# Overlapping the preparation and the transitions of a four-network graph kernel

**Trace summary.** How to read it: one execution, slowest core, us unless ns; L and a number is a source line. 1 busy time by engine, 2 the same in 40 slices (tenths; PEclk the granted TensorE clock), 3 DMA queues, 4 the chain that set the end, 5 groups by cost and what they waited for, 6 DMA issues and landing times.

```text
span 8471.0 us, 149167 instructions
## 1 busy us (share of the span) xinstructions
PE 6718.8 (79%) x53013; PEld 4571.6 (54%) x53013; DVE 6622.0 (78%) x10347; ACT 2174.4 (26%) x3078; POOL 5801.5 (68%) x5403
## 2 busy tenths in 40 slices
PE   0499699799889979997999588757758888888882
PEld 0366599566656656665666377656643333333330
DVE  4644388599879978996999466435549999999998
ACT  0266100344344424443444100000001111111110
POOL 1377577677677757775777377757767777777771
PEclk9999799799989989998999676667769999999996
DMA  3255222233233323332333122111113444444443
GB/s 130 71 159 157 62 69 66 72 100 100 79 91 100 100 70 99 100 100 70 100 100 100 43 53 53 43 36 30 30 21 137 168 160 176 173 159 172 176 164 111
DMA packets 374993, 846.52 MB, mean 100 GB/s; under 512 B 184683, under 2 KB 290431, under 8 KB 337716
## 3 DMA queue, kind: packets, MB, share of 16 engines
q1 hardware_dynamic: 199569, 726.00, 23.9%
q0 software_dynamic: 170800, 65.55, 6.8%
q10 hardware_dynamic: 4464, 52.82, 1.5%
HBM read 387.54 MB, written 456.18 MB: 100 GB/s over the span
## 4 chain that ended last, share of the span: by engine, by line
issue 34%; DVE 33%; POOL 22%; DMA 5%; PE 4%; DVEq 1%; SPq 0%; ACT 0%; POOLq 0%
POOL arena L675 19%; DVE arena L1545 7%; DVE arena L1706 4%; DVE arena L1735 4%; DVE arena L1538 3%; POOL arena L688 3%; DVE arena L1749 3%; PE ps L961 2%; DVE arena L1726 2%; DVE arena L1580 2%; DVE arena L1446 1%; DMA arena<-dst_rows,arena 1%; DVE arena L1453 1%; DVE arena L1695 1%; DMA arena<-table,index 1%
## 5 line engine op out<-in xcount | busy, mean ns | idle before, releaser
L675 POOL DMA_INDIRECT arena<-table,index x3007 | 2975.3, 989 | 1167.6 <-issue 832.1
L961 PE MATMUL ps<-arena 128*128 128x80 bf16 (+1 forms) x37200 | 2070.7, 218 | 238.1 <-DVE arena L1420 130.8
L961 PEld LDWEIGHTS ps<-arena 128*128 128x128 bf16 x37200 | 1976.5, 103 | 434.1 <-issue 240.1
L1000 PE MATMUL ps<-kW3s,arena 128*128 128x256 f32 x6448 | 1832.4, 407 | 0.0
L707 POOL DMA_INDIRECT arena<-table,index x806 | 1421.0, 1763 | 294.5 <-issue 248.8
L1545 DVE TENSOR_REDUCE arena<-arena 128x32 f32<-128x512 f32 x1612 | 1610.8, 1005 | 0.0
L1000 PEld LDWEIGHTS ps<-kW3s,arena 128*128 128x128 f32 x6448 | 1097.3, 190 | 452.3 <-issue 367.4
L675 POOL DMA_INDIRECT arena<-rel,index x961 | 1010.9, 1052 | 448.2 <-issue 279.3
L1145 PE MATMUL ps<-arena 128*128 128x512 f32 x1612 | 858.4, 690 | 343.0 <-DVE arena L1695 288.4
L1538 DVE TENSOR_TENSOR arena<-ps,arena 128x512 f32<-128x512 f32 x1612 | 1078.9, 676 | 43.8 <-DMA arena<-table,index 37.7
L1145 PEld LDWEIGHTS ps<-arena 128*128 128x128 f32 x1612 | 348.6, 223 | 842.1 <-issue 436.9
(11 more groups left out here) (295 smaller groups left out, 5933.0 us busy)
## 6 DMA issues: line engine op xcount, KB each, us to landing
arena<-h_dram SPq DMA_DIRECT2D x124, 1664.0 KB
sum_rows<-arena SPq DMA_DIRECT2D x62, 3328.0 KB, 10.5
peak_rows<-arena SPq DMA_DIRECT2D x62, 1664.0 KB, 17.1
arena<-table,index POOLq DMA_INDIRECT x3813, 5.6
h_dram<-arena ACTq DMA_DIRECT2D x31, 1664.0 KB
sums<-arena SPq DMA_DIRECT2D x186, 208.0 KB
arena<-pick_index SPq DMA_DIRECT2D x124, 256.0 KB
sums<-arena SPq DMA_DIRECT2D x62, 416.0 KB
```

The source lines that it names most:

```text
L675: nc.gpsimd.indirect_dma_start(r[:, u * C:(u + 1) * C], None, tables[st], bass.IndirectOffsetOnAxis(index[:, s, u:u + 1], 0))\
L961: mm = nc.tensor.matmul(to, hot[s][:, near, c * P:(c + 1) * P], part[:, near, :], start=(near == 0 and q == 0), stop=(near == NEAR - 1 and ...
L1000: m = nc.tensor.matmul(ps[:, b, j * CC:(j + 1) * CC], h2s[s][:, (2 * i + j) * P:(2 * i + j + 1) * P], kW3s[:, :], start=False, stop=(j == ...
```

**Old kernel.**

| what | value |
|---|---|
| time, median of 3 | 8469.91 us (8466.94 to 8473.24) |
| profiled execution: its own time, span | 8472.77 us, 8471.0 us |
| busy PE, VectorE, ScalarE, GpSimd | 6718.8, 6622.0, 2174.4, 5801.5 us |
| first node table handed to the DMA | 304.9 us |
| mean granted TensorE clock | 0.884 |

**Task.**

```python
edge_index = jnp.stack([src, dst])
x = layernorm(x + L0(x, edge_index, ...))   # GCN, two layers, 16 -> 48 -> 32 -> 16
x = layernorm(x + L1(x, edge_attr_6, ...))  # four layers: msg = einsum('ei,eio->eo', nodes[src], w(edge_attr_6))
x = layernorm(x + L2(x, edge_index, edge_type_8, ...))  # two relational layers, 8 relations
x = layernorm(x + L3(x, edge_attr_16, ...)) # attention: softmax over the edges of a destination

def _rgcn_layer(x, src, dst, edge_type, W, root, bias):
    out = x @ root + bias
    for r in range(8):
        mask = (edge_type == r).astype(x.dtype)
        s = segment_sum(x[src] * mask[:, None], dst)
        cnt = segment_sum(mask, dst)
        out = out + (s / clip(cnt, 1.0)[:, None]) @ W[r]
    return out
```

**Patch.**

- The first six loads have a semaphore of their own, and what needs only them is done ahead of the other loads. The row numbers are found early, the table of destinations is stored right behind the loads, and the row gathers go into four buffers instead of two; the relation passes stand between the counts of the gathered rows.
- ScalarE casts the three parts of the edge attributes and the eight relation one-hots (VectorE did). Buffers are shared anew so that these can live at the same time.
- Each stage's first two index loads and pick loads are issued before its table is ready, and the first two one-hot sets of a stage are built at the end of the stage before. The table splits are one instruction for each part instead of five.
- Dense work turns a group while the one before is multiplied. In the relational stages the product by relation comes first, fills whole PSUM banks in a ring of four, and its table is written in five pieces on a semaphore of its own; the plain table of the picks is written and read back before it.
- Ahead of the attention stage the table is written before the memsets, and the first three index loads are issued early.

The diff, cut to its core:

```diff
-            for to, frm in LOADS:
+            for to, frm in LOADS[:FIRST_LOADS]:
+                sp.dma_start(to, frm).then_inc(first_loaded, 16)
+            for to, frm in LOADS[FIRST_LOADS:]:
                 sp.dma_start(to, frm).then_inc(loaded, 16)
 
+            sp.wait_ge(dstf_made, 1)
+            sp.dma_start(dst_rows, dstf[:, :]).then_inc(dst_stored, 16)
+
...
+                if st:
+                    gb = gather_base(st)
+                    for s in range(2):
+                        sp.wait_ge(gathered[s], gb[s])
+                        sp.dma_start(index[:, s, :], idx_v[:, s, :]).then_inc(index_loaded[s], 16)
+                    sp.wait_ge(hot_made, NEAR * NCH * st)
+                    for s in range(2):
+                        load_pick(s, s)
+                    if name == "rgcn1":
+                        sp.wait_ge(relhot_stored, 16)
+                        sp.dma_start(rel_hots.rearrange("p a b -> p (a b)"), rel_hot).then_inc(relhot_loaded, 16)
                 sp.wait_ge(table_ready, st + 1)
                 if kind == "weighted":
-                    w = 256 if C == 32 else 128
-                    sp.wait_ge(y_taken, NT * (st - 5))
-                    sp.dma_start(tables[st].rearrange("(p t r) c -> p (t r c)", t=NT, r=REL),
-                                 ysb[:, :, 0:w].rearrange("p t c -> p t c")).then_inc(table_written, 16)
+                    if C == 32:
+                        sp.dma_start(table16.rearrange("(p t) c -> p t c", t=NT), X[:, :, :]).then_inc(table_written, 16)
+                    else:
+                        sp.dma_start(table32.rearrange("(p t) c -> p t c", t=NT), feat[:, :, 0:32]).then_inc(table_written, 16)
                 elif C == 32:
                     sp.dma_start(tables[st].rearrange("(p t) c -> p t c", t=NT), feat[:, :, 0:32]).then_inc(table_written, 16)
                 else:
                     sp.dma_start(tables[st].rearrange("(p t) c -> p t c", t=NT),
                                  (nodes if st else feat)[:, :, 0:16]).then_inc(table_written, 16)
...
                     tf = table_f.rearrange("p a b -> p (a b)")[:, 0:FAR * NEAR * CP].rearrange("p (b c) -> p b c", c=CP)
                     sp.dma_start(tf[:, 0:full, :], picked_table[0:full * P, :].rearrange("(b p) c -> p b c", p=P))\
                         .then_inc(table_back, 16)
                     sp.dma_start(tf[0:N - full * P, full, :], picked_table[full * P:N, :]).then_inc(table_back, 16)
+                if kind == "weighted":
+                    w = 256 if C == 32 else 128
+                    rel_v = tables[st].rearrange("(p t r) c -> p t (r c)", t=NT, r=REL)
+                    for t0 in range(0, NT, TABLE_PIECE):
+                        t1 = t0 + TABLE_PIECE
+                        sp.wait_ge(y_taken, y_before(st) + (t1 - 1) // (512 // w) + 1)
+                        sp.dma_start(rel_v[:, t0:t1, :], ysb[:, t0:t1, 0:w]).then_inc(rel_written, 16)
...
-                if st:
-
-                    sp.wait_ge(agg_gathered, 16 * NT * st)
-                def load_pick(k, s):
-                    sp.dma_start(pick_in[s][:, 0:m * P], pick_v[:, k, D * P:CH * P].broadcast_to([P, m * P]))\
-                        .then_inc(pick_loaded[s], 16)
-
-                if m:
-                    if st:
-                        sp.wait_ge(hot_made, NEAR * NCH * st)
+                if not st:
                     load_pick(0, 0)
                 over_chunks(sp, body)
                 store(NCH - 2, 1)
...
+            pool.wait_ge(dst_stored, 16)
             for t in range(NT + 1):
-                if t >= 2:
-                    pool.wait_ge(pre_pe2, t - 1)
-                nc.gpsimd.indirect_dma_start(edge_rows[t % 2][:, :], None, dst_rows,
-                                             bass.IndirectOffsetOnAxis(rowno[:, t:t + 1], 0)).then_inc(pre_gather[t % 2], 16)
+                if t >= ROW_RING:
+                    pool.wait_ge(pre_pe2, t - ROW_RING + 1)
+                nc.gpsimd.indirect_dma_start(edge_rows[t % ROW_RING][:, :], None, dst_rows,
+                                             bass.IndirectOffsetOnAxis(rowno[:, t:t + 1], 0)).then_inc(pre_gather[t % ROW_RING], 16)
...
+            act.wait_ge(loaded, 16 * (len(LOADS) - FIRST_LOADS))
+            for i in range(3):
+                if i:
+                    act.wait_ge(ea_less, i)
+                nc.scalar.activation(ea_p[i], ea_all, ACT.Copy).then_inc(ea_split, 1)
+            for i in range(3):
+                act.wait_ge(ea_stored[i], 48)
+            for r in range(REL):
+                act.wait_ge(rel_found, r + 1)
+                nc.scalar.activation(rel_hot_sb.rearrange("p (k u) r -> p k u r", k=NCH)[:, :, :, r],
+                                     relf[r].rearrange("p (k u) -> p k u", u=CH)[:, :, CH - RP:CH], ACT.Copy).then_inc(relhot_made, 1)
...
+            def first_hots(st):
+                hots(st, 0, 0)
+                hots(st, 1, 1)
+
+            act.wait_ge(lanes_made, 1)
+            first_hots(2)
             dense_copies(2)
...
-                act.wait_ge(lanes_made, 1)
-                hots(st, 0, 0)
-                hots(st, 1, 1)
                 over_chunks(act, chunk)
+                if d + 1 < DEPTH:
+                    first_hots(st + 1)
                 act.wait_ge(to_gelu, d + 1)
...
                     return
                 dense_copies(d)
                 w = REL_W[d][1]
-                for t in range(NT):
-                    act.wait_ge(y_ready, NT * n + t + 1)
-                    nc.scalar.activation(ysb[:, t, 0:w], ps[0:NP, 2 + t % 2, 0:w], ACT.Copy).then_inc(y_taken, 1)
+                if n:
+                    act.wait_ge(rel_written, 16 * (NT // TABLE_PIECE))
+                per = 512 // w
+                for q, t0 in enumerate(range(0, NT, per)):
+                    num = min(per, NT - t0)
+                    act.wait_ge(y_ready, y_before(6 + n) + q + 1)
+                    nc.scalar.activation(ysb[:, t0:t0 + num, 0:w],
+                                         ps[0:NP, Y_BANKS[q % 4], 0:num * w].rearrange("p (t c) -> p t c", c=w), ACT.Copy)\
+                        .then_inc(y_taken, 1)
                 if n == 0:
...
-                for g in range(NG):
+
+                def turn(g):
                     if NG * d + g >= 2:
                         pe.wait_ge(featT_ready, NG * d + g - 1)
                     for j in range(min(GROUP, NT - g * GROUP)):
                         m = nc.tensor.transpose(ps[0:cin, g % 2, j * NP:(j + 1) * NP],
                                                 src_t[:, g * GROUP + j, 0:cin], ident[0:NP, 0:NP])
                     m.then_inc(transposed, 1)
-                pe.wait_ge(featT_ready, NG * (d + 1))
-                for W, width, bank in products:
-                    for t in range(NT):
-                        m = nc.tensor.matmul(dense_out(bank, width, t), featT[0:cin, t * NP:(t + 1) * NP], W,
-                                             start=True, stop=True)
+
+                def product(g):
+                    pe.wait_ge(featT_ready, NG * d + g + 1)
+                    for W, width, bank in products:
+                        for t in range(g * GROUP, min((g + 1) * GROUP, NT)):
+                            m = nc.tensor.matmul(dense_out(bank, width, t), featT[0:cin, t * NP:(t + 1) * NP], W,
+                                                 start=True, stop=True)
+                    return m
+
+                if d in REL_W:
+                    for g in range(NG):
+                        turn(g)
+                    W, width = REL_W[d]
+                    per = 512 // width
+                    base = y_before(d - 1)
+                    for q, t0 in enumerate(range(0, NT, per)):
+                        t1 = min(t0 + per, NT)
+                        pe.wait_ge(featT_ready, NG * d + (t1 - 1) // GROUP + 1)
+                        if q >= 4:
+                            pe.wait_ge(y_taken, base + q - 3)
+                        for t in range(t0, t1):
+                            mm = nc.tensor.matmul(ps[0:NP, Y_BANKS[q % 4], (t - t0) * width:(t - t0 + 1) * width],
+                                                  featT[0:cin, t * NP:(t + 1) * NP], W, start=True, stop=True)
+                        mm.then_inc(y_ready, 1)
+                    for g in range(NG):
+                        m = product(g)
+                    m.then_inc(dense_done, 1)
+                    pe.wait_ge(y_taken, base + -(-NT // per))
+                    return
+                for g in range(NG + 1):
+                    if g < NG:
+                        turn(g)
+                    if g:
+                        m = product(g - 1)
                 m.then_inc(dense_done, 1)
-                if d in REL_W:
-                    n = d - 7
-                    W, width = REL_W[d]
-                    for t in range(NT):
-                        if NT * n + t >= 2:
-                            pe.wait_ge(y_taken, NT * n + t - 1)
```

(148 more changed lines are left out.)

110 lines of the change are left out of this document (26 added, 84 removed).

**Estimate beforehand.** The prediction took preparation, with VectorE as the path, and the gaps between stages to matter, the stages unchanged. Terms 107 + 38 + 40 + 25 + 19 + 6 = 235 us from 8470, some given back: 8243 us, range 8205 to 8290.

**Effect.** The edit saved 2.5% of the run time.

The changed kernel takes 8257.8 us (median of 4, 8255.0 to 8260.2) against 8469.2 us before (8466.9 to 8473.2): a ratio of 0.975, 95% interval 0.9733 to 0.9767, or 211.4 us less. The profiled execution took 8260.1 us, with a span of 8258.3 us. Of the four executions of one experiment, the kernel with two row buffers, two ran disturbed (8475.1 us at a lower granted clock, and 14968.9 us) and are left out of what follows.

What follows compares the result with a forecast made beforehand.

Steps and rivals of the forecast that it cites:

- Preparation: Start up to the first table at 304 us, VectorE being the path: about 107 us less.
- nearly all of the 80 us of waiting for gathers would be filled: Preparation: four row buffers and relation passes between the counts fill nearly all of VectorE's 80 us of waiting for row gathers.
- only the last nine counts keep a wait: End of the preparation's counting: the last nine counts have nothing between them and keep some 8 us of waiting.
- 72, 13, 8 and 10: Preparation: 80 us of waits filled but some 8; relation casts 13.31, edge casts 8; some 10 moved ahead of loads.
- Relational gaps: Ahead of both relational layers: by-relation table starts early, stays bound by its own 25 us; 38 and 40 us less.
- The gaps ahead of the four MLP layers: In each MLP layer the 3.41 us index load and its issue leave the path: 6 us each, 25 in all.
- Graph layers: Merged table splits and early one-hots give 5 us at the first graph layer and 14 at the second.
- Attention stage: Merged table splits and early one-hots at the attention stage: 6 us less.
- Given back by waits not seen: Whole kernel: some of the 235 us is given back by unseen waits, so 8243 us from 8470.
- The way to the other side: Every gap: early one-hots (22 and 6 us) delay work, pieces contend with first gathers, transfers bound the ring: 8500 us.

**Why the prediction was right, and where it missed.**

The forecast was 8243 us, 8205 to 8290; measured were 8257.8. The main cause of the 211 us is the preparation, 111.5 us less up to the start of the first stage's sums. Most of that is waiting: VectorE waited 81.5 us for the gathers of destination rows before the change and waits 7.3 after it, because other passes stand between the counts and four row buffers let more gathers be under way. Next to it stand the two gaps ahead of the relational stages, where work no longer stands in a row, 79 us. A gap here is the time from the last chunk's sum of one stage to the first of the next.

- *Preparation: 107 us were forecast to the first table and 5 more to the first chunk.* It was 109.4 us to the first table and 2.1 behind it. The forecast that nearly all of the 80 us of waiting for gathers would be filled holds, 74.2 us less, and so does the forecast that only the last nine counts keep a wait, 7.3 us where 8 were put. But more gathers under way and passes between the counts were not both needed for most of it. With two row buffers alone put back the kernel lost 14.7 us, with the passes behind the loop of counts alone 18.9, with both 60.8; the waits were then 23.7, 25.8 and 70.5 us. By the timelines the rest of the 109.4 is 13.3 us of relation casts and 8.0 of edge casts that ScalarE does now, 9.5 less of waiting for the loads, 3.6 of waiting for a store behind the casts, and 1 of small steps; none of these was tried alone. The terms that the prediction names (72, 13, 8 and 10) add up to 103 and not 107; the store's 3.6 is the one it doesn't name. The loads are 29, not 28.
- *Relational gaps: 38 and 40 us.* 38.4 and 40.3 us were measured, but the first is right in part by luck. The forecast took the whole 38 from the stretch up to the first gather, with the by-relation table bound by its own 25 us. That stretch, from the end of the norm, fell by 33.1 us (74.6 to 41.5), as the table in five pieces took 32.4 us from the first issue to the last landing; another 5.8 us came behind the first gather, which the forecast had not in it. The gap is also unsteady: with the same code for it, but other edits elsewhere, it took 111.6 to 115.9 us against the changed kernel's 118.4. With the table written in one piece the kernel lost 11.2 us, with the plain products put first 14.1; the rest, read from the chains and not tried alone, is the index load of 3.4 us, the second table of 6.3 (11.4 in the second layer) and the bank-wide copies.
- *The gaps ahead of the four MLP layers: 25 us.* 20.1 us. The index load has left the path as forecast: the three gaps between MLP layers are 5.7, 7.0 and 4.7 us shorter. The gap ahead of the first MLP layer gave 2.6, because it has the graph network's last dense step in it, and the stretch with that step grew by 2.2 us.
- *Graph layers: 5 us at the first and 14 at the second.* Here the forecast failed: it was 2.1 and 1.5 us. The step that failed is the one that gave 14 us to the second layer for merged table splits and early one-hots and put nothing against the new order of the dense steps, in which TensorE turns one group and multiplies the one before by turns. The splits and one-hots gave 7.4 us (from the table to the first pick matmul 28.1 us before, 20.7 after; by the chain, not tried alone). The stretch ahead of the table gave 5.5 back, 4.9 of it in the two dense steps: each takes 17.3 us where 14.7 and 15.1 were needed, since TensorE was busy in nearly all of the time already and now stays at the 1.2 GHz level (granted clock 0.50, against 0.58 to 0.66 before). With the old order put back the kernel took 8237.4 us, 227.2 less than the kernel before on the same chip, and the two gaps behind the graph layers took 12.0 us less: the change carries that loss with it.
- *Attention stage: 6 us.* 5.2 us.
- *Given back by waits not seen: 8 us, the 235 of the terms less the 227 of the forecast.* The eight stages, which the prediction put at no change, are together 4.3 us longer, 3.9 of it in the first relational stage; the cause is not settled.
- *The way to the other side: early one-hots delay what stands behind them, the pieces contend with the first gathers, and the transfers bound the row gathers; 8500 us.* None of it came. From a stage's last sum to the first transpose behind it the gaps grew by 0.7 us at most (50.7 to 51.4 ahead of the second relational stage), the first gather is issued only after the last piece has landed (4679.48 us against 4679.22), and with four row buffers a row gather came every 2.2 us.

By the Trainium skill's page "TensorE: Matmul & The Clock Gate", in "What's actually happening", the throttled level is the default and activity releases it. The restored order agrees, with 0.71 in the first products; the alternating order does not, with 17.32 busy us in 17.33 at 0.50, nor do the products of the first relational gap, with 30.80 busy us in 30.80 at 0.50, and here the measurement decides.

**What to carry to other kernels.**

Two ways to fill one wait don't add: before building both, see whether either fills it, and look for the tail that only one of them reaches. Interleaving two kinds of work on one engine can gain no more than that engine's idle time in the stretch (0.6 us in the first dense step of the kernel before), so read it first, and read the granted clock after. A load that depends on nothing in the gap belongs ahead of the gap's first wait in its queue; and a wait in that queue for one transfer (9.5 us for the plain table in the second relational gap) holds all that stand behind it.

**What the runs showed of the hardware.**

- With transposes and matmuls in turns of four to ten instructions, TensorE stayed at a granted clock of 0.50 for 17.3 us of unbroken work, twice, and the matmul with the MLP root weights took 365 ns at the median over 200; with all transposes first the clock reached 0.71 and that median was 256 ns. But all transposes first is not enough: in the first relational gap, in that order, TensorE stayed at 0.50 for 30.8 us of unbroken products behind a short stretch at full clock. What keeps the level down wasn't tried.
- Row gathers of 125 rows of 3224 bytes came one every 2.2 us with four in flight (22 in 49 us) and one every 3.8 us with two (26 in 98 us). Issued early and waited for late they cost VectorE no idle time, as the Trainium skill's page "DMA: Bandwidth & Descriptors" advises in "Rules for kernel authors", and the counts with a pass ahead of them agree, as none of them waited in the changed kernel.
